# Attention and feed-forward on one core: all turns in one block, and the score tiles made in four column tiles

**Trace summary.** The page is one execution under the profiler, slowest core; times in us unless marked ns, Lnnn a source line. Parts: engine busy times, 40 slices in busy tenths (PEclk is TensorE's granted clock), DMA queues, the critical chain, the costliest instruction groups (busy, mean ns, idle before and its releaser), DMA issues. The chain is left out here.

```text
span 660.0 us, 10907 instructions
## 1 busy us (share of the span) xinstructions
PE 567.8 (86%) x3729; PEld 293.0 (44%) x3729; DVE 408.2 (62%) x915; ACT 446.9 (68%) x576; POOL 265.0 (40%) x306
## 2 busy tenths in 40 slices
PE   0669499999999889999899699999898799899983
PEld 0657145343435455443444355444444465224522
DVE  5889577877476477968485377968485544511122
ACT  4335777876787547876777567876777667798660
POOL 3424633334426333343435253343426353254441
PEclk9969799999999789999999799999999899799997
DMA  8002442121322343011232243011231243011001
GB/s 247 0 1 70 125 116 72 32 62 25 99 60 60 107 104 94 28 57 33 75 83 54 72 143 97 27 52 39 60 94 53 57 145 93 24 59 43 23 15 37
DMA packets 50675, 45.18 MB, mean 68 GB/s; under 512 B 9036, under 2 KB 44988, under 8 KB 50620
## 3 DMA queue, kind: packets, MB, share of 16 engines
q1 hardware_dynamic: 49468, 43.61, 23.8%
q10 hardware_dynamic: 1152, 0.85, 0.5%
HBM read 11.41 MB, written 4.19 MB: 24 GB/s over the span
## 5 line engine op out<-in xcount | busy, mean ns | idle before, releaser
L1617 ACT ACTIVATE f_probs<-sc_ps,shift 128x1024 f32<-128x1024 f32 (+3 forms) x384 | 332.7, 900 | 108.4 <-PE sc_ps L1515 102.3
L1515 PE MATMUL sc_ps<-f_q_stack,f_k_stack 104*128 104x512 bf16 (+3 forms) x768 | 196.0, 346 | 31.5 <-ACT f_probs L1617 16.0
L1532 PE MATMUL att_ps<-f_probs,f_v_sb 128*32 128x512 f32 (+3 forms) x1536 | 167.8, 511 | 6.2 <-POOL f_probs L1681 6.2
L1674 POOL TENSOR_SCALAR_AFFINE_SELECT f_probs<-f_probs 128x512 f32<-128x512 f32 x128 | 94.8, 741 | 134.7 <-ACT f_probs L1617 134.4
L1515 PEld LDWEIGHTS sc_ps<-f_q_stack,f_k_stack 104*128 104x128 bf16 x768 | 48.5, 99 | 196.2 <-ACT f_probs L1617 119.5
L1681 POOL TENSOR_TENSOR f_probs<-f_probs,f_near 128x512 f32<-128x512 f32 x64 | 77.8, 1215 | 133.9 <-ACT f_probs L1617 133.9
L1452 PE MATMUL aux_ps<-w2T,f_h_hi 128*128 128x256 f32 x256 | 71.9, 314 | 0.0
L1661 POOL TENSOR_TENSOR f_h_lo<-f_hid,f_h_hi 128x512 fp32r<-128x512 f32 x36 | 47.1, 1317 | 43.9 <-DVE f_h_hi L1739 43.9
L1452 PE MATMUL aux_ps<-w2T,f_h_lo 128*128 128x256 f32 x256 | 62.8, 278 | 0.0
L1532 PEld LDWEIGHTS att_ps<-f_probs,f_v_sb 128*32 128x32 f32 x1536 | 31.1, 109 | 69.2 <-issue 44.8
L1729 DVE TENSOR_TENSOR f_probs<-f_probs,f_near 128x512 f32<-128x512 f32 x48 | 36.7, 764 | 31.4 <-ACT f_probs L1617 30.4
(11 more groups left out here) (204 smaller groups left out, 729.7 us busy)
## 6 DMA issues: line engine op xcount, KB each, us to landing
f_q_stack<-f_q_parts SPq DMA_DIRECT2D x192, 64.0 KB
f_k_stack<-f_k_parts SPq DMA_DIRECT2D x96, 64.0 KB, 2.2
xn<-in_L_attn_hidden_states SPq DMA_DIRECT2D x4, 1024.0 KB, 6.7
f_attT<-f_att_raw SPq DMA_DIRECT2D x126, 32.0 KB
f_rden_bc<-f_den SPq DMA_DIRECT2D x60, 64.0 KB
s_w_nat<-in_L_ffn_w SPq DMA_DIRECT2D x2, 1024.0 KB, 9.4
f_x_res<-in_L_attn_hidden_states SPq DMA_DIRECT2D x4, 512.0 KB, 4.9
out_y<-f_x_res SPq DMA_DIRECT2D x4, 512.0 KB, 3.2
```

The costliest lines, as they stand in the source:

```text
L1515: last = pe.matmul(sc_ps[:, 2 * u + hh, lo:CH], k_stack[0:KROWS + T, h // REP, kb * P:(kb + 1) * P], q_stack[0:KROWS + T, SLOT[n], 2 * u + ...
L1532: last = pe.matmul(att_ps[32 * q:32 * q + 32, n % 2, lo:CH], v_sb[:, kb, j * VW:j * VW + 32], probs[:, i % NPROB, q, lo:CH], start=(kb == ...
L1617: act.activation(probs[:, i % NPROB, us, lo:CH], sc_ps[:, us, lo:CH], ACT.Exp, bias=shift[:, 0:1], scale=HD ** -0.5).then_inc(exp_done, 1)
L1674: pool.affine_select(out=block_probs, in_=block_probs, compare_op=ALU.is_ge, fill=0.0, base=0, pattern=[[0, NQ], [1, P]], channel_multipli ...
```

**Starting point.**

| | before |
|---|---|
| median of 3 runs | 663.1 us (663.02 to 665.38) |
| the profiled execution | 661.63 us, span 660.0 us |
| PE busy | 567.8 us (86%), 3729 matmul instructions |
| ACT busy | 446.9 us (68%) |
| DVE, POOL busy | 408.2 us (62%), 265.0 us (40%) |
| exponentials: idle before them | 108.4 us, of which 102.3 us released by score matmuls |
| score matmuls: idle before them | 31.5 us, of which 16.0 us released by exponentials |
| granted TensorE clock, mean | 0.952 of full speed |

**Task.**

```python
q = (xn @ Wq).reshape(B, S, 16, 16);  k, v = (xn @ Wk), (xn @ Wv)   # 8 heads, each repeated twice
score = 0.7 * norm(x) + 0.3 * div        # top 33% of the tokens are landmarks, widened by 2 each way
mask = causal & ((i - j < 128) | landmark[j])
probs = softmax(q @ k.T / 4 + where(mask, 0, -10000))
s = (probs @ v) @ Wo
h = gelu(xn @ ternary(w1).T + b1);  f = h @ ternary(w2).T + b2      # 1024 hidden features
out = x + s * silu(f)
```

**Change tried.** All turns are written out into one block (the loop over the two middle turns goes), and no semaphore is set back between them. A table holds what each semaphore gains in each kind of turn, and every wait adds the count reached before its turn. The waits that stood at the end of a turn go; some waits are added at the places that use what the turn before left (they show as waits for a count of 0 or under `or prev`). On ScalarE the reload of the exponential's table moves within the end of the turn. Each score matmul of 128 keys becomes four matmuls of 32 keys, each with its own output partitions, over the same queries.

```diff
+                gains = ((kstack_in, 208, 400, 400), (q_in0, 112, 336, 336), (q_in1, 112, 336, 336), (q_in2, 0, 336, 224),
...
+                def turn(b, main, prep, prev, x_next, reached):
+                    def into(sem, n):
+
+                        return reached[sem.num] + n
...
-                                for s in k_late if late_k else ():
-                                    sp.wait_ge(s, 16 * NPART)
...
 def scores(i, u):
...
-                                if i >= 1:
-                                    pe.wait_ge(exp_done, 2 * (i - 1) + u + 1)
+                                if i >= 1 or prev:
+                                    pe.wait_ge(exp_done, into(exp_done, 2 * (i - 1) + u + 1))
                                 for hh in range(2):
                                     h = g * NQ + 2 * u + hh
-                                    last = pe.matmul(sc_ps[:, 2 * u + hh, lo:CH], k_stack[0:KROWS + T, h // REP, kb * P:(kb + 1) * P],
-                                                     q_stack[0:KROWS + T, SLOT[n], 2 * u + hh, lo:CH], start=True, stop=True)
+                                    for j in range(0, P, 32):
+                                        last = pe.matmul(sc_ps[j:j + 32, 2 * u + hh, lo:CH], k_stack[0:KROWS + T, h // REP, kb * P + j:kb * P + j + 32],
+                                                         q_stack[0:KROWS + T, SLOT[n], 2 * u + hh, lo:CH], start=True, stop=True)
                                 last.then_inc(sc_done, 1)
...
-                    clear_semaphores()
-
-                turn(None, False, True, False, None)
-                turn(0, True, True, False, x[1])
-                with nc.Fori(1, B - 1) as b:
-                    turn(b, True, True, True, x[b + 1])
-                turn(B - 1, True, False, True, None)
+                reached = {sem.num: 0 for sem in sems}
+                parts = []
+                for kind, args in [(0, (None, False, True, False, None)), (1, (0, True, True, False, x[1]))] + \
+                                  [(2, (b, True, True, True, x[b + 1])) for b in range(1, B - 1)] + [(2, (B - 1, True, False, True, None))]:
+                    parts.append(turn(*args, dict(reached)))
+                    for sem, *gain in gains:
+                        reached[sem.num] += gain[kind]
+
+                with nc.Block(no_gpsimd_drain=True) as block:
+                    @block.sync
+                    def _(sp):
+                        for sp_turn, *_ in parts:
+                            sp_turn(sp)
...
+                clear_semaphores()
```

More of the change, by code:

```diff
@@ new lines, in sp_turn, with fill_q, fill_k, fill_far @@
+                    def sp_turn(sp):
+                        def fill_q(n):
+                            c, g = n % NG // GROUPS, n % GROUPS
+                            if n in FREED_BY and main:
+                                sp.wait_ge(sc_done, into(sc_done, 2 * (GROUP_END[FREED_BY[n]] + 1)))
+                            sp.wait_ge(q_split, into(q_split, QT * c + g // QT + 1 if n >= NG else 0))
+                            cs = slice(c * CH, (c + 1) * CH)
+                            for i in range(NPART):
+                                sp.dma_start(q_stack[i * HD:(i + 1) * HD, SLOT[n % NG], :, :],
+                                             q_parts[half_rows(g), g // QT, QPART[i], cs]).then_inc(q_in[SLOT[n % NG]], 16)
+                            sp.dma_start(q_stack[KROWS:KROWS + T, SLOT[n % NG], :, :],
+                                         later_tile[:, cs].unsqueeze(1).to_broadcast([T, NQ, CH])).then_inc(q_in[SLOT[n % NG]], 16)
+                        def fill_k(g, first=False):
+                            sp.wait_ge(k_split, into(k_split, 0 if first else NC))
+                            if main and not first:
+                                sp.wait_ge(sc_done, into(sc_done, 2 * (GROUP_END[GROUPS + g] + 1)))
+                            landed = k_late[g - 2] if first else kstack_in
+                            for i in range(NPART):
+                                sp.dma_start(k_stack[i * HD:(i + 1) * HD, 2 * g:2 * g + 2, :],
+                                             k_parts[g * 2 * HD:(g + 1) * 2 * HD, KPART[i], :]).then_inc(landed, 16)
+                        def fill_far():
+                            sp.wait_ge(far_done, into(far_done, 1))
+                            if main:
+                                sp.wait_ge(sc_done, into(sc_done, 2 * NSTEP))
+                            sp.dma_start(k_stack[KROWS:KROWS + T, :, :], far.unsqueeze(1).to_broadcast([T, KVH, S])).then_inc(kstack_in, 16)
+                        def att_group(n):
+                            c, g = n // (H // NQ), n % (H // NQ)
+                            sp.wait_ge(att_out, into(att_out, n + 1))
+                            if g == 0 and (c == 1 or prev):
+                                sp.wait_ge(aux_done, into(aux_done, 1 + [i for i, j in enumerate(jobs) if j[1] == "out_proj"][n_prev - 1 + c * TC]))
+                            h = g * NQ
+                            last_group = not prep and n == NG - 1
+                            for q in range(2 if last_group else NQ):
+                                row = (h % HT + q) * HD
+                                sp.dma_start(attT[row:row + HD, h // HT, :], att_raw[32 * q:32 * q + HD, :]).then_inc(att_in, 16)
+                            if not last_group:
+                                sp.dma_start(den[h * TC:(h + NQ) * TC, :], att_raw[HD:P:32, :]).then_inc(att_in, 16)
+                        def spread_rden(n):
+                            sp.wait_ge(rden_done, into(rden_done, n + 1))
+                            for m in norms[n][1]:
+                                for s in range(TC):
+                                    src = rden[m * HT * TC + s:(m + 1) * HT * TC:TC, :]
+                                    sp.dma_start(rden_bc[:, m, s * P:(s + 1) * P],
+                                                 src.unsqueeze(1).to_broadcast([HT, HD, P])).then_inc(rden_in, 16)
+                        if main:
+                            xb = x[b].rearrange("(t p) d -> p t d", p=P)
+                            ob = out[b].rearrange("(t p) d -> p t d", p=P)
+                            if prev:
+                                xp = x[b - 1].rearrange("(t p) d -> p t d", p=P)
+                                op = out[b - 1].rearrange("(t p) d -> p t d", p=P)
+                                spread_rden(0)
+                                sp.wait_ge(hid_split, into(hid_split, 0))
+                                sp.wait_ge(hid_split_pool, into(hid_split_pool, 0))
+                                sp.dma_start(x_prev[:, :, :], xp[:, TC:T, :]).then_inc(xprev_in, 16)
+                            sp.wait_ge(xT_done, into(xT_done, 0))
+                            if prev:
+                                sp.wait_ge(dots_done, into(dots_done, 0))
+                            if prep:
+                                sp.dma_start(xn[:, :, :], x_next.rearrange("(t p) d -> p t d", p=P)).then_inc(x_in, 16)
+                            if not prev:
+                                fill_q(2)
+                                fill_k(2, True)
+                            fill_q(3)
+                            if not prev:
+                                fill_k(3, True)
+                            sp.dma_start(x_res[:, :, :], xb[:, 0:TC, :]).then_inc(xres_in, 16)
+                            if not prep:
+                                sp.dma_start(xn[:, TC:T, :], xb[:, TC:T, :]).then_inc(xres_in, 16)
+                            att_group(0)
+                            fill_q(4)
+                            if prev:
+                                sp.wait_ge(y_done, into(y_done, TC))
+                                sp.dma_start(op[:, TC:T, :], x_prev[:, :, :]).then_inc(y_out, 16)
+                            att_group(1)
+                            fill_q(5)
+                            att_group(2)
+                            fill_q(6)
+                            att_group(3)
+                            spread_rden(own)
+                            fill_q(7)
+                            if prep:
+                                fill_k(0)
+                            att_group(4)
+                            if prep:
+                                fill_q(NG + 2)
+                                fill_k(1)
+                            sp.wait_ge(y_done, into(y_done, n_prev + TC))
+                            sp.dma_start(ob[:, 0:TC, :], x_res[:, :, :]).then_inc(y_out, 16)
+                            att_group(5)
+                            if prep:
+                                fill_q(NG)
+                                fill_k(2)
+                            else:
+                                spread_rden(own + 1)
+                            att_group(6)
+                            if prep:
+                                fill_k(3)
+                                fill_q(NG + 1)
```

(159 more changed lines are left out.)

969 lines of the change are left out of this document (382 added, 587 removed).

**Outcome.** Run time went down by 0.84%.

| | before | changed |
|---|---|---|
| median of 13 runs each | 664.62 us (661.97 to 666.54, and one of 1328.18) | 659.13 us (654.71 to 661.79) |
| changed / before | 1 | 0.9916, 95% interval 0.9899 to 0.9934 |
| the profiled execution | 661.63 us, span 660.0 us | 657.99 us, span 652.9 us |
| granted clock, mean | 0.952 | 0.958 |

The change takes off 0.8%. Forecast were 2.3% (15 of 663 us). The one launch of 1328.18 us is left out of the ratio. The page of the changed kernel: the totals of all engines and the three groups that make up most of its attention steps. L1639 is the exponential, L1532 the score matmul, L1549 the values matmul (busy us, mean ns of one | idle before, releaser).

What follows compares the result with a forecast made beforehand. It took ScalarE and TensorE as almost level, with ScalarE's two exponentials needing 2.23 us a full step. Terms of 4 (tiles), 7 (turn-end stops) and 4 us (clock) gave 15 us off: 648 us, range 636 to 661.

Steps and rivals of the forecast that it cites:

- the stops at the turn ends: At each turn's end, one block removes PE waits of 9.7 us; about 3 us stays in the longest, leaving 7 us gain.
- the score tiles: In attention steps, quarter-tile score matmuls remove the fixed tile-change cost, some 0.25 us a step, for about 4 us in all.
- the clock: After each turn's end, without the gap the clock stays up longer: 1 to 2 us a turn, 4 us in all.
- The score tiles only move the passage between tile sizes where a job stands: In about 34 of 48 steps a turn, with projection or feed-forward matmuls, tile-change costs move from values to jobs.
- The steps without a job bring 4 us of 14: In 14 steps a turn without other TensorE work, 4 x 14 x 0.25 = 14 us, about 4 us expected at the end.
- More score instructions may not overlap, up to 690 us: Slower case at 384 score pairs: extra weight loads cost 0.1 us each, 38 us less 11 us, so about 690 us.

**Why the prediction was wrong.**

The forecast was 648 us from 663, the measured change 664.6 to 659.1 us, inside the range of 636 to 661. The direction was right; of the 15 us forecast 5.5 came. The 15 us were the sum of 7 us from the stops at the turn ends, 4 us from the score tiles and 4 us from the clock.

**Main cause.** All of the gain comes from the single block, and part of what it gains is paid back, a few steps later and outside the span of the instructions. With the block alone the kernel took 656.7 us (0.987 of before), with the quarter-size score tiles alone 665.8 us (1.001, interval 0.998 to 1.004). The block shortened the three edges between turns (from a turn's last step to the first exponential of the next) by 8.8 us (1.60, 5.47 and 1.76). But in turn 3 the first six steps got 4.3 us longer: VectorE stands at a wait for the next sequence's load, the products that empty the output projection's accumulators are behind it in its order, and TensorE, which feeds the exponentials, stands without a free one. With the layer norm statistics moved behind those products the changed kernel took 649.8 us, and the kernel before 661.3 us: without the stall the block is worth 10.5 us (without the tiles, 650.8 us) to 11.5 us (with them), with it 5.5 to 7.8 us. And by medians 3.0 us more of the device time lie outside the span from the first to the last instruction (1.75 us before, 4.75 us changed).

**"Removing the stops at the turn ends gives 7 us, out of 9.7 us of waits."** Gained were 8.8 us, but from other places than said. The 6.1 us wait before turn 1 gave nothing that shows: with the block end gone the scores waited 5.1 us for the DMA of the landmark rows, which starts no earlier. I had left 3 us of it for that. The other two stops, 3.6 us of waits, gave 3.4 us. What I had not counted was the loop's edge. It had a wait of its own, put down to issue (5.2 us), since its releaser is no block end; with the loop written out and the blocks kept, this edge fell by 4.0 us.

**The steps that failed.** First, the gain at the edges was carried to the end unchanged. It was larger than forecast, 8.8 us for 7, but then 4.3 us came back in the stall and 3.0 us outside the span, which leaves about 1.5 us. Second, the 4 us for the tiles measured as nothing, and third, the 4 us for the clock can't be found as such (both below). The other 4 us of the measured 5.5 lie in steps that got shorter elsewhere, 2.8 us of them in turn 4 of the trace; what shortened them isn't shown, and the clock may be part of it. The trace of before had the warning on the stall behind the first of these: the step with the second half of the output projection took 7.42 us in turn 2 and 2.94 us in turn 3, on the same work. The turn behind the loop's edge was fast because TensorE was late there and the load was not: it was asked for 2.9 us after the turn's first exponential, and 6.4 us after it in turn 2. With the loop alone written out the edge gave 4.0 us, the load came 6.1 us after the first exponential and the same step of turn 3 took 9.62 us: 666.4 us in all, nothing gained.

**"The score tiles only move the passage between tile sizes where a job stands."** Right, and shown: around values the passage fell by 0.23 us (1.11 to 0.88), around the job it rose by 0.25 us (1.39 to 1.64), and the step stayed at 2.50 to 2.52 us. The Trainium skill, TensorEngine Tiling (Array Packing), section Key Properties, says that changing the tiling mode drains TensorE while tiles of one mode run independently; the traces fit both. For the first, a passage costs time (these 0.25 us a step), though no trace shows what the engine does in it; for the second, a pair of 512-wide score tiles takes 0.61 us in two matmuls as in eight.

**"The steps without a job bring 4 us of 14."** This term, 4 us, was mis-sized: they brought nothing that can be measured, 665.8 us with the tiles alone, and 649.8 us with them against 650.8 us without when the block and the later statistics are in. The intervals leave room for about 1 us of gain. A full step without a job lasts 1.99 to 2.01 us in both kernels, which is ScalarE's own pace of two exponentials; I had priced it at twice the duration of one in the profile (2.23 us), though they follow each other every 1.0 us. Only a few shorter or uneven steps gained (1.93 to 1.71 us in step 45 of each turn), and others lost as much. The count of steps was off too: by the kernel's table of jobs 31, 33, 33 and 24 of the 48 steps of the four turns carry such work, not 34 in each, so there were more steps without it (71, not 56), and still no gain.

**"A clock that stays up gives 4 us."** The clock did stay up longer, but its price isn't shown. At the start of turn 2 the fall came later (a pair of 384-wide score tiles took 0.51 us against 0.82), but it came: the values behind it took 1.94 us in both kernels, nearly twice the 1.06 us of the full clock (the lower of its two levels, 1.2 in place of 2.4 GHz). The mean granted clock over whole launches is 0.956 in the changed kernel and 0.957 with the block alone, against 0.946 before and 0.945 with the tiles alone (medians; 0.96 with the later statistics and the block). What this gave is part of the steps and edges measured above and can't be told apart from them, so the 4 us stand unconfirmed.

**"More score instructions may not overlap, up to 690 us."** It didn't happen: TensorE was busy with scores for 199.2 us against 196.0.

**What stays open.** What the kernels with one block do in the 3 us more outside their instruction span; with the blocks kept and the loop written out it didn't grow (1.8 us). The median of the block alone lies 2.4 us under that of the changed kernel, with intervals that overlap, so the tiles may cost a little beside the stall or nothing. The later statistics gave 9.3 us by the medians: 7.0 us in the span, which fits the 7.4 us of the two stalled steps, and 2.1 us outside it. In the kernel before they gave 2.3 to 2.7 us, where the one stalled step shows 4.5 us.

**What to carry to other kernels.**

When a gap in front of a stretch is taken away, look at what runs on through the gap: here the load queue, with its 1 MB for the next sequence. What was ready in time before is late by the length of the gap, and if an engine with one order waits for it ahead of work that others need, the gap comes back there; the wait belongs behind that work. Repetitions of one step with different times (7.42 and 2.94 us) show such a hidden slack before any change. Compare the device time with the span of the trace as well: part of a gain inside the span (7.1 us here) can be lost outside it (3.6 us were left of the device time). And a fixed cost of a passage between two kinds of work is saved only where the number of passages falls, not where they move.

**What the runs showed of the hardware that had not been expected.**

The jump back of the loop over turns had cost about 4.0 us more than the end of a block with its cleared semaphores (edges of 23.03 us against 19.02 us when written out), and the profile put the wait down to issue. Removing the block ends beside it gave only 1.6 to 1.8 us each.

Four 32-column matmuls over the same 512 columns, each with its own weight load, run fully side by side: 16 of them took 1.05 us where 4 full ones took 1.02 us.

VectorE held products that were ready behind a wait of 4.77 to 6.65 us for a DMA. The Trainium skill, DVE: scalar operands, raw-bit mode, write accounting and state across instructions, section Flops that outlive an instruction, calls its queue one in-order queue; the traces agree: in the changed kernel the matmuls that the first products read ended at 229.88 us, the load arrived and the statistics started at 231.77 us, and the first product started behind them at 232.84 us.

The one block in place of one per turn lengthened what a launch takes beyond the span of its instructions, from 1.75 to 4.75 us by the medians (3.9 us with the block alone, 1.8 us with the loop written out and the blocks kept).
